# A graph layer over pairs of nodes: the load of x ahead of the store of the split products, and the weighted sums ahead of the small products

### What is the reference?

```python
def _mlp(x, W1, b1, g, beta, W2, b2):
    h = x @ W1 + b1
    mu = jnp.mean(h, axis=-1, keepdims=True)
    var = jnp.var(h, axis=-1, keepdims=True)
    h = (h - mu) * jax.lax.rsqrt(var + LN_EPS) * g + beta
    h = jax.nn.gelu(h, approximate=False)
    return h @ W2 + b2
b, n, d = slots.shape                      # 128, 64, 128
ei = jnp.broadcast_to(slots[:, :, None, :], (b, n, n, d))
ej = jnp.broadcast_to(slots[:, None, :, :], (b, n, n, d))
edge_feat = jnp.concatenate([ei, ej], axis=-1)
edge_out = _mlp(edge_feat, We1, be1, ge, bge, We2, be2)
w = adjacency * (1.0 - jnp.eye(n, dtype=slots.dtype))
messages = jnp.einsum('bij,bijd->bid', w, edge_out)
delta = _mlp(jnp.concatenate([slots, messages], axis=-1), Wn1, bn1, gn, bgn, Wn2, bn2)
return slots + delta
```

### What does the change do?

On SyncE the load of x for quad k+3 is issued ahead of the store of the split products of quad k+2. On TensorE, in every odd unit, the weighted sums of a batch stand directly behind the unit's product and ahead of the small product; before, they stood behind the small product. Nothing else differs.

```diff
--- before.py
+++ after.py
@@ -301,10 +301,10 @@
                     load_r(k + 1)
                     load_g(k + 1, 0)
                     load_s(k + 1, 0)
+                if (k + 3).exists():
+                    load_x(k + 3)
                 if (k + 2).exists():
                     store_products(k + 2)
-                if (k + 3).exists():
-                    load_x(k + 3)
 
             schedule(iteration)
             for n in range(2):
@@ -812,6 +812,11 @@
                         if k.unit(u) == 2:
                             pe.wait_ge(rT_done, 1)
                         u_product(k, u)
+                    w = u - W_LAG
+                    if w % 2:
+                        of, w = (k, w) if w > 0 else (prev, w + UNITS)
+                        if of.exists():
+                            weighted_sum(of, w // 2)
                     if u == 1 and k.c == 0:
                         pe.wait_ge(w2_loaded, 16)
                         pe.wait_ge(fold_in, 1)
@@ -859,11 +864,6 @@
                         if two:
                             pe.wait_ge(ab_done, (k + 2).count())
                         transpose_n1(prev)
-                    w = u - W_LAG
-                    if w % 2:
-                        of, w = (k, w) if w > 0 else (prev, w + UNITS)
-                        if of.exists():
-                            weighted_sum(of, w // 2)
 
             schedule(iteration)
```

### What does the profiler show before the change?

The page is one execution under the profiler, slowest core; times in us unless marked ns, Lnnn a source line. Parts: engine busy times, 40 slices in busy tenths (PEclk is TensorE's granted clock), DMA queues, the critical chain, the costliest instruction groups (busy, mean ns, idle before and its releaser), DMA issues.

```text
span 850.3 us, 25478 instructions
## 1 busy us (share of the span) xinstructions
PE 740.6 (87%) x10916; PEld 567.9 (67%) x10916; DVE 674.8 (79%) x811; ACT 581.4 (68%) x518; POOL 472.8 (56%) x832
## 2 busy tenths in 40 slices
PE   4688998888989989998899989888998888988995
PEld 3566776666767667776677766666776666766774
DVE  5868987669768879787789868878788779767994
ACT  4467776667657767676677767766677677656874
POOL 5665554655446655556655546665456655456612
PEclk8789999899989999999999999999899999999998
DMA  6666556565456674575665555775466565465640
GB/s 188 145 153 145 136 128 140 119 161 118 104 119 161 162 158 114 110 165 122 159 141 142 126 136 125 163 162 128 96 158 147 135 165 129 95 140 137 138 98 13
DMA packets 176304, 114.38 MB, mean 135 GB/s; under 512 B 54848, under 2 KB 165440, under 8 KB 176192
## 3 DMA queue, kind: packets, MB, share of 16 engines
q1 hardware_dynamic: 176192, 112.75, 57.2%
HBM read 81.27 MB, written 31.46 MB: 133 GB/s over the span
## 4 chain that ended last, share of the span: by engine, by line
PE 38%; DMA 22%; DVE 16%; issue 12%; POOL 7%; ACT 3%; SPq 2%; POOLq 0%
DMA xin<-in_xw 21%; PE up L737 15%; PE msg L759 14%; DVE z L616 11%; POOL ab_hl L328 4%; PE p L700 3%; POOL ab_hl L326 2%; ACT ab L460 2%; PE p L701 2%; PE p L776 2%; PE p L775 2%; DVE hpre L589 1%; SPq L231 1%; PE p L768 1%; DVE stats L595 1%
## 5 line engine op out<-in xcount | busy, mean ns | idle before, releaser
L616 DVE TENSOR_TENSOR z<-up,rwa 128x1024 f32<-128x1024 f32 x512 | 603.9, 1218 | 150.2 <-PE up L737 147.8
L493 ACT ACTIVATE g<-z 128x2048 f32<-128x2048 f32 x256 | 491.8, 1921 | 135.7 <-DVE z L616 135.1
L737 PE MATMUL up<-gmov,lsta 114*128 114x512 f32 x1024 | 319.0, 434 | 10.3 <-DMA lsta<-store_s 7.9
L759 PE MATMUL msg<-g,wsel 128*32 128x129 f32 x8192 | 291.3, 285 | 0.1
L759 PEld LDWEIGHTS msg<-g,wsel 128*32 128x32 f32 x8192 | 218.2, 113 | 51.1 <-issue 34.7
L737 PEld LDWEIGHTS up<-gmov,lsta 114*128 114x128 f32 x1024 | 186.2, 202 | 85.1 <-issue 61.6
L400 POOL TENSOR_TENSOR vpe<-mv,eps 128x2 f32<-128x2 f32 x32 | 6.3, 198 | 188.8 <-DVE mv L599 188.8
L700 PE MATMUL p<-xin,w1c 128*128 128x256 f32 x64 | 26.2, 497 | 85.5 <-DMA xin<-in_xw 79.0
L700 PEld LDWEIGHTS p<-xin,w1c 128*128 128x128 f32 x64 | 11.2, 220 | 98.1 <-issue 91.4
L453 ACT ACTIVATE abT<-p,be1c_col 128x256 f32<-128x256 f32 x32 | 15.2, 474 | 73.0 <-PE p L701 72.9
L376 POOL TENSOR_TENSOR wsel<-xin,const 128x512 f32<-128x512 f32 x32 | 35.6, 1114 | 45.0 <-PE msg L759 44.7
(11 more groups left out here) (107 smaller groups left out, 722.2 us busy)
## 6 DMA issues: line engine op xcount, KB each, us to landing
gmov<-store_ab SPq DMA_DIRECT2D x64, 512.0 KB, 5.7
xin<-in_xw SPq DMA_DIRECT2D x32, 576.0 KB, 6.1
store_ab<-ab_hl SPq DMA_DIRECT2D x32, 512.0 KB, 3.7
gmov<-store_ab SPq DMA_DIRECT2D x64, 256.0 KB, 6.6
store_s<-s_hl SPq DMA_DIRECT2D x32, 256.0 KB, 4.0
lsta<-store_s SPq DMA_DIRECT2D x128, 64.0 KB
out_x<-outs SPq DMA_DIRECT2D x32, 128.0 KB, 6.7
store_r<-rT SPq DMA_DIRECT2D x32, 64.0 KB, 1.8
```

Source lines behind the costliest of these rows:

```text
L493: nc.scalar.activation(g[:, s:s + 2, :, 0:D].rearrange("q s t f -> q (s t) f"), z[:, s:s + 2].rearrange("q s t f -> q (s t) f"), ACT.Gelu) ...
L616: nc.vector.tensor_tensor(z[:, u % Z_RING], up[k.unit(u) % U_RING][:], rv.unsqueeze(2).to_broadcast([128, TILES, D]), ALU.mult).then_inc(z ...
L737: last = nc.tensor.matmul(up[n % U_RING][:, 4 * par:4 * par + 4, :].rearrange("q t f -> q (t f)"), selector[:, h], gmov[pair][0:K_ROWS, 2 ...
L759: last = nc.tensor.matmul(msg[32 * c:32 * c + 32, 0:D + 1], ws[:, at0:at0 + 32], g[:, u % Z_RING, tile, 0:D + 1], start=(u % 8 == 0 and tl ...
```

### How long did it take before?

| | |
|---|---|
| time, median of 3 runs | 849.8 us (847.77 to 851.64) |
| profiled execution | 852.51 us, span 850.3 us |
| TensorE matmul busy | 740.6 us, 87% |
| VectorE busy | 674.8 us, 79% |
| ScalarE busy | 581.4 us, 68% |
| GpSimd busy | 472.8 us, 56% |
| mean granted clock of TensorE | 0.945 of full speed |
| DMA, mean | 135 GB/s |

### Faster or slower?

The edit saved 9.6% of the run time.

| | before | both parts of the change |
|---|---|---|
| time, median | 850.7 us (4 runs) | 770.5 us (4 runs, 768.6 to 770.9) |
| ratio | | 0.904, 95% interval 0.899 to 0.910 |
| profiled span | 850.3 us | 768.3 us |
| TensorE matmul busy | 740.6 us (87%) | 714.5 us (93%) |
| mean granted clock | 0.945 | 0.985 |

The time lies inside the range of 732 to 792 us and 13 us above the predicted 757 us. The page after the change, busy by engine, granted clock in 40 slices, and the groups that answer to those of before: source line, engine, operation, count, then busy us, mean ns of one, idle before it with what ended most of that.

What follows compares the result with a forecast made beforehand. The prediction took the kernel to be bound, where the change acts, by the just-in-time load of x, held behind a store. Its terms summed as 850 - 79 - 45 + 30 = 756 us; it predicted 757 us, between 732 and 792.

Steps and rivals of the forecast that it cites:

- wait for x: On TensorE ahead of the first feature product: idle time ending on the arrival of x, about 79 us, would go.
- what comes back: Small products reach readers later and batch 0's weighted sums wait for the message copy: 1 us a quad, 30 us.
- The mechanism: On the DMA queue: x, issued ahead of the store, goes out some 6 us earlier, covering waits of at most 4.1 us.
- clock term: On TensorE after the idle: weighted sums and unit products run slow, about 1.6 us a quad, 29 times, up to 45 us.
- The strongest way to end slower: Later small products hold VectorE, the message copy TensorE, 3 to 4 us; gathers late; about 860 us; chance of slower 0.03.
- One step: On TensorE: the new order alone, without the earlier load, would cover only 1 us of each wait for x.

### Why was the prediction right, and what was off in it?

Forecast were 757 us, in a range of 732 to 792 us; measured were 770.5 us with both parts. The sum of the forecast was 850 - 79 (wait for x) - 45 (low clock) + 30 (new waits). By the profiles it is 850.3 - 79.0 - 36.1 (low clock, read from the kernel with the load alone) + 33 (what comes back) = 768 us, the span after. The mechanism is the forecast one; of the 12 us by which the sum is too low, 9 us lie in the clock term and 3 us in what comes back.

**The main cause: x was issued too late, and now is not.** Before, the load of x stood in the queue behind the store of the split products, and TensorE waited 79.0 us for it in 29 quads, up to 4.1 us each. Issued ahead of the store, 6.6 us earlier, x lands some 3.6 us before it is read, and the wait is gone. With that load moved alone the kernel took 757.9 us against 852.3 us (ratio 0.887, 0.881 to 0.893). With x left behind the store and loaded a whole quad earlier into a fifth slot it took 764.3 us (0.897). With the new order on TensorE alone it took 858.4 us (1.006, 1.002 to 1.010). The gain is the load's, and the order costs.

**The clock term was right in kind and too large.** The prediction gave up to 45 us for matmuls that ran slow behind the idle time: 1.6 us a quad, 29 times. With the load alone TensorE's busy time fell from 740.6 to 704.5 us, so the term measured 36 us in that profile, which is of the fastest of the four executions (752.7 us; the median is 757.9 us). The granted clock between 100 and 700 us rose from 0.95 to 1.00 of full speed, which is 2.4 GHz; the low level is 1.2 GHz. Not every wait lowers it. In the timeline of the kernel before, 17 of the 29 waits for x are followed by products that take up to twice as long, and 12 are not. So a slow stretch cost about 2.1 us (36 us over 17), more than the 1.6 us of the forecast, and there were fewer of them. The length of the wait alone does not decide. In the kernel with the new order alone TensorE idled 3.14 us ahead of a feature product at 419.04 us and the unit products behind took 1.29 us, but after 2.73 us of idle time one quad later they took 2.26 us:

```profile
419.04 0.67 PE L700 MATMUL p<-xin,w1c 128*128 128x256 f32 x2 [3.14 <-DMA xin<-in_xw]
...
419.79 1.29 PE L737 MATMUL up<-gmov,lsta 114*128 114x512 f32 x4
...
443.87 0.67 PE L700 MATMUL p<-xin,w1c 128*128 128x256 f32 x2 [2.73 <-DMA xin<-in_xw]
...
444.62 2.26 PE L737 MATMUL up<-gmov,lsta 114*128 114x512 f32 x4
```

Counting the slow stretch once for each wait is what made the term too large. The Trainium skill, "TensorE: Matmul & The Clock Gate", Part 1, knows the same two levels and says that the engine's recent activity selects between them; these traces agree: the granted clock of the same stretch is 0.95 with the waits for x and 1.00 without them.

**What comes back: 30 us forecast, about 33 us found.** The 33 us are 23 us of new idle time on TensorE and 10 us of longer busy time, taken up below. The prediction had 1 us a quad because the small products reach their readers later and the weighted sums of batch 0 wait for the message copy. That wait is there: 15.6 us, 31 times, 0.5 us each. The chain of waits with both parts shows what stands behind it:

```profile
394.51 0.66 PE p L788 x4
...
395.19 0.42 DVE outs L606
395.62 1.14 DVE z L616
...
399.21 0.29 ACT ms L474
```

The node output (L788) now comes behind the weighted sums, VectorE waits for it (23.9 us in all) and scales the second unit of batch 0 after it, and ScalarE's GELU of that batch waits for this. Behind the GELU come the two copies of the feature products (from 398.60 us), behind them the message copy, and the weighted sums start at 399.63 us. So a later small product and the place of the copy on ScalarE make this wait together, as forecast. Another 5.6 us are idle time ahead of unit products (7.8 against 2.2 us), which the prediction did not have. This is not a price of the new order: with the load alone it is 16.3 us.

TensorE's busy time is 10.0 us longer with both parts than with the load alone, 714.5 against 704.5 us. What makes it up stays open. Little of it is longer work: in the five stretches of a quad (of eight, one for each batch) in which TensorE waits for nothing, the time from one batch of weighted sums to the next is, by the medians, 13.81 us together with both parts and 13.73 us with the load alone (read from the timelines, 60 to 740 us). That is 0.1 us a quad.

**The strongest way to end slower did not happen.** It had VectorE and the message copy hold the engines 3 to 4 us a quad, and gathers late, about 860 us in all. With both parts the median quad is 22.54 us against 21.83 us with the load alone: 0.7 us. 0.6 us of it lies around the message copy: from the weighted sums ahead of it to those behind it are 3.61 us with both parts (396.02 to 399.63 us), and between the same two batches 3.02 us with the load alone (386.83 to 389.85 us). The medians of the runs differ by 12.6 us (770.5 against 757.9). With the message copy put ahead of the two others on ScalarE the kernel took 766.4 us: its wait fell from 15.6 to 0.6 us, and the idle time at the first unit products of a quad rose from 7.8 to 18.0 us. What TensorE waits for there, likely the first gather of the quad, is not shown.

**One step was wrong and cost nothing in the sum.** The prediction said that the new order alone would cover 1 us of each wait. It covered none: the wait for x was 80.9 us with the order alone and 79.0 us before. The load of x for the next quad was released by work that itself follows the feature product (hidden product on TensorE, VectorE, GELU and copy on ScalarE, split on GpSimd, store), so the wait closed a loop. Filling the gap with work that stays in the loop leaves its length as it is, and three batches of weighted sums stand between the feature product and the hidden product in both orders: at full clock VectorE takes up the hidden product 8.8 us behind the start of the feature product in the old order and 8.9 to 9.0 us in the new one. That the gain is none is measured, and two ways to load x earlier, ahead of the store and into a fifth slot, both broke the loop.

### What carries over to other kernels?

On a queue that issues strictly in order, look at what each issue waits for: a load whose slot is free should not stand behind a store that waits for late work, and the reader's idle time together with the low clock after it is what the move can give. Before filling a gap with other work, follow the chain from the end of the gap back to its cause; if the chain comes round to the same place, only work taken out of the loop, or a loop that is cut, makes it shorter. Test two parts of a change apart: here one gave 94 us and the other took 13 us of it back.

### What did the runs show of the hardware that was not expected?

- The same 128x128 product takes longer on TensorE where it comes first behind the weighted sums, which write 32 columns at a time: for the first half of the hidden product (L775) the mean is 300 ns with both parts and 274 ns with the load alone. The unit products (L737) behind it are shorter in return. On the chain of waits, with both parts and then with the load alone:

```profile
381.81 1.02 PE msg L759 x32
382.83 0.42 PE p L775 x2
...
383.92 0.94 PE up L737 x4
```

```profile
394.56 1.02 PE msg L759 x32
395.58 1.13 PE up L737 x4
396.71 0.22 PE p L775 x2
```

In these rows what comes first behind the weighted sums pays 0.2 us: the hidden product takes 0.42 instead of 0.22 us for its first pair with both parts, and the unit products take 1.13 instead of 0.94 us with the load alone. From one batch of weighted sums to the next it is 3.05 us (381.81 to 384.86 us) and 3.04 us (394.56 to 397.60 us), so the order costs nothing around the hidden product. The Trainium skill, "TensorEngine Tiling (Array Packing)", Key Properties, says that a change of the tiling mode drains the engine; the rows fit that, with one change into the weighted sums and one out of them in either order, though no run here tells a drain from another cause.

- Idle time of about 3 us on TensorE is followed by the low clock in some quads and not in others: after 17 of 29 waits before the change, and in one pair after the shorter wait and not after the longer, as shown above.
